# State-space mixer block on one core: pair heads swap row halves in odd batches, biases in 64-column matmuls, scores in quarters

**Profile.** How to read it: one execution, slowest core, us unless ns; L and a number is a source line. 1 busy time by engine, 2 the same in 40 slices (tenths; PEclk the granted TensorE clock), 3 DMA queues, 4 the chain that set the end, 5 groups by cost and what they waited for, 6 DMA issues and landing times.

```text
span 4578.9 us, 138853 instructions
## 1 busy us (share of the span) xinstructions
PE 4428.7 (97%) x50880; PEld 2773.6 (61%) x50880; DVE 3836.3 (84%) x6715; ACT 3169.3 (69%) x7496; POOL 1972.5 (43%) x1676
## 2 busy tenths in 40 slices
PE   1999999999999999999999999999999999999999
PEld 0566666666666666666666656666666666666665
DVE  6788888888888888888888888888888888888886
ACT  3677777677776777776777777777767776767775
POOL 3443444444445444444444444433444344444444
PEclk9999999999999999999999999999999999999999
DMA  4333323333223333223333233332233332333321
GB/s 113 96 120 103 98 68 100 122 113 99 90 74 114 120 108 100 70 92 122 120 99 97 72 102 122 112 100 78 85 115 120 103 99 69 98 122 116 100 89 67
DMA packets 364083, 458.29 MB, mean 100 GB/s; under 512 B 15267, under 2 KB 277667, under 8 KB 362915
## 3 DMA queue, kind: packets, MB, share of 16 engines
q1 hardware_dynamic: 363622, 450.86, 30.8%
HBM read 413.05 MB, written 37.75 MB: 98 GB/s over the span
## 4 chain that ended last, share of the span: by engine, by line
PE 79%; DMA 7%; DVE 6%; issue 4%; SPq 4%; DVEq 0%; ACT 0%; POOL 0%; ACTq 0%; POOLq 0%
PE bank L1076 26%; PE bank L1106 10%; DMA xn<-in_u_dram 7%; PE bank L1248 5%; PE bank L1241 5%; PE bank L1240 5%; PE bank L1127 5%; PE bank L1135 5%; PE bank L1227 4%; PE bank L1176 4%; PE bank L1150 2%; PE bank L1142 2%; DVE ld L839 2%; SPq L331 1%; SPq L348 1%
## 5 line engine op out<-in xcount | busy, mean ns | idle before, releaser
L539 ACT ACTIVATE ld<-ld,gw 128x128 f32<-128x128 f32 x3072 | 935.9, 389 | 43.0 <-POOL ld L466 42.0
L1076 PE MATMUL bank<-x_hi,w_hi 128*128 128x512 f16 x2304 | 877.6, 381 | 17.1 <-DVE x_lo L802 11.8
L1076 PE MATMUL bank<-x_hi,w_lo 128*128 128x512 f16 x2304 | 875.2, 380 | 0.0
L1076 PE MATMUL bank<-x_lo,w_hi 128*128 128x512 f16 x2304 | 875.1, 380 | 0.0
L481 POOL TENSOR_TENSOR state<-state,dec 128x256 f32<-128x256 f32 x256 | 161.7, 632 | 1119.4 <-PE bank L1135 1109.7
L466 POOL TENSOR_SCALAR_AFFINE_SELECT ld<-ld 128x1024 f32<-128x1024 f32 x384 | 429.6, 1126 | 437.9 <-DMA ld<-cum_all 437.9
L839 DVE TENSOR_TENSOR ld<-bank,ld 128x512 f32<-128x512 f32 x768 | 493.1, 684 | 144.4 <-PE bank L1106 144.4
L1106 PE MATMUL bank<-arena 64*64 64x128 f32 x16384 | 565.2, 275 | 0.0
L554 ACT ACTIVATE sig<-bank,scales 128x512 f32<-128x512 f32 x256 | 175.9, 687 | 475.1 <-PE bank L1076 475.1
L488 POOL TENSOR_TENSOR res<-res,bout_bc 128x512 f32<-128x512 f32 x128 | 178.3, 1393 | 750.6 <-DMA res<-in_u_dram 750.6
L1106 PEld LDWEIGHTS bank<-arena 64*64 64x64 f32 x16384 | 441.4, 132 | 96.6 <-issue 64.3
(11 more groups left out here) (164 smaller groups left out, 8951.9 us busy)
## 6 DMA issues: line engine op xcount, KB each, us to landing
ld<-cum_all SPq DMA_DIRECT2D x384, 512.0 KB, 5.1
ecum<-ecum_all SPq DMA_DIRECT2D x256, 256.0 KB
arena<-cum_all SPq DMA_DIRECT2D x128, 512.0 KB, 6.8
xn<-in_u_dram SPq DMA_DIRECT2D x32, 1024.0 KB, 10.4
res<-in_u_dram SPq DMA_DIRECT2D x128, 256.0 KB, 5.6
out_dram<-res SPq DMA_DIRECT2D x128, 256.0 KB, 2.1
arena<-in_w_in_dram SPq DMA_DIRECT2D x4, 1216.0 KB, 9.0
wo<-in_w_out_dram SPq DMA_DIRECT2D x1, 2048.0 KB
```

The costliest lines, as they stand in the source:

```text
L539: e = nc.scalar.activation(v, v, ACT.Exp, bias=gw[:, 2 * i + b, h:h + 1])
L1076: m = mm(bank[:, :], w[:, k, c0:c0 + P], x[:, k, :], start=(k == 0 and i == 0), stop=(k == KD - 1 and i == 2))
```

**Starting point.**

- median of the runs: 4581.74 us
- profiled execution, its own time: 4580.73 us
- span of the profile: 4578.9 us
- TensorE (PE) busy: 4428.7 us, 97%
- TensorE weight loads (PEld) busy: 2773.6 us, 61%
- VectorE (DVE) busy: 3836.3 us, 84%
- ScalarE (ACT) busy: 3169.3 us, 69%
- GpSimd (POOL) busy: 1972.5 us, 43%
- mean granted TensorE clock: 0.996 of full
- chain of waits that ended last: TensorE 79%, DMA 7%, VectorE 6%

**Computes.**

```python
proj = jnp.einsum('bsd,kd->bsk', u, W_in)
z, x, B_raw, C_raw, dd_dt, dd_A, trap_raw, angles = jnp.split(proj, sp, axis=-1)
Bm = _rms(B_raw, Bn_w)[:, :, None, :] + B_bias      # 32 heads, 64 states each
Cm = _rms(C_raw, Cn_w)[:, :, None, :] + C_bias
...
Bm, Cm = (rot(Bm), rot(Cm))                         # rotary rotation by cos, sin of angles
...
def step(h, inp):
    a_t, gb_t, c_t, x_t = inp
    h = a_t[:, :, None, None] * h + x_t[..., None] * gb_t[:, :, None, :]
    y = jnp.einsum('bhpn,bhn->bhp', h, c_t) + D[None, :, None] * x_t
    return (h, y)
...
y = ys.transpose(1, 0, 2, 3) * jax.nn.silu(z)
return jnp.einsum('bsk,dk->bsd', y.reshape(b, s, D_INNER), W_out)
```

**Modification.** The head j of a pair lies in half j of the partitions in even batches and in the other half in odd batches (`rows_of`). Everything that reads or writes by head follows: the score products, the state matmuls, `to_heads`, `rotate`, and the decay factors `dec`. The score products take 32 instead of 64 weight columns, so there are twice as many. `rotate` is four matmuls of 64 weight columns and 256 moving columns instead of one of 128 and 512. `to_heads` has eight matmuls of 64 moving columns instead of four of 128. The state part of the outputs is ordered by head and then batch, odd batches going to the bank dA. All rotations but two use the bank dB; `to_heads` always writes gp1, and stands later in the list.

```diff
+        def rows_of(j, b):
+
+            half = DS * (j ^ (b % 2))
+            return slice(half, half + DS)
...
             def products(it, n):
...
-                            r = slice(DS * j, DS * j + DS)
+                            r = rows_of(j, b)
                             tok = (2 * i + b) * T
-                            for half in range(0, T, T // 2):
-                                m = mm(cbank[j][half:half + T // 2, (2 * q + b) * T:(2 * q + b + 1) * T],
-                                       bh[r, g % 2, q, tok + half:tok + half + T // 2], ch[r, g % 2, q, tok:tok + T],
+                            for part in range(0, T, T // 4):
+                                m = mm(cbank[j ^ b][part:part + T // 4, (2 * q + j) * T:(2 * q + j + 1) * T],
+                                       bh[r, g % 2, q, tok + part:tok + part + T // 4], ch[r, g % 2, q, tok:tok + T],
                                        start=True, stop=True, skip_group_check=True)
...
             def outputs(it, n):
...
-                else:
-                    pe.wait_ge(yc_ok.sem, yc_ok.at(it, n - 2))
+                if n > 1:
+                    pe.wait_ge(yc_ok.sem, yc_ok.at(it, n - 1))
...
-                for b in range(2):
-                    for h in range(HG):
+                for h in range(HG):
+                    for b in range(2):
                         q, j = h // 2, h % 2
                         tok = 2 * i + b
                         rows = slice(HD * h, HD * h + HD)
-                        r = slice(DS * j, DS * j + DS)
-                        m = mm(ybank[i][rows, 256 + b * T:256 + (b + 1) * T], state[r, 2 * g + q, tok, :],
-                               ch[r, g % 2, q, tok * T:(tok + 1) * T], start=True, stop=True, skip_group_check=True)
+                        r = rows_of(j, b)
+                        into = dA[rows, i * T:(i + 1) * T] if b else ybank[i][rows, 256:256 + T]
+                        m = mm(into, state[r, 2 * g + q, tok, :], ch[r, g % 2, q, tok * T:(tok + 1) * T], start=True, stop=True,
+                               skip_group_check=True)
...
             def to_heads(it, g):
...
-                for h in range(HG):
-                    q, j = h // 2, h % 2
-                    m = mm(state_bank(g)[DS * j:DS * j + DS, q * 128:q * 128 + 128].rearrange("p (b d) -> p b d", b=NB),
-                           mh[:, g * HG + h, :], fs[:, :, HD * h:HD * h + HD], start=True, stop=True, skip_group_check=True)
+                into = gp1[:, 0:256].rearrange("p (q b d) -> p q b d", q=2, b=NB)
+                for e in range(2):
+                    for h in range(HG):
+                        q, j = h // 2, h % 2
+                        m = mm(into[rows_of(j, e), q, e::2, :], mh[:, g * HG + h, :], fs[:, e::2, HD * h:HD * h + HD],
+                               start=True, stop=True, skip_group_check=True)
...
             def rotate(it, g, q, which):
...
-                mm(head_bank(g, q, which)[:, :], rot[0:NR, which, 2 * pair:2 * pair + 2, :].rearrange("p j n -> p (j n)"),
-                   trig[0:NR, :], start=True, stop=True).then_inc(rot_mm.sem, 1)
+                into = head_bank(g, q, which)[:, :].rearrange("p (c e t) -> p c e t", c=2, e=2)
+                angles = trig[0:NR, :].rearrange("p (c e t) -> p c e t", c=2, e=2)
+                for e in range(2):
+                    for j in range(2):
+                        m = mm(into[rows_of(j, e), :, e, :], rot[0:NR, which, 2 * pair + j, :], angles[:, :, e, :], start=True, stop=True,
+                               skip_group_check=True)
+                m.then_inc(rot_mm.sem, 1)
...
             def main(it, pre):
...
                     products(it, 2 * g + 1)
                     if g:
-                        to_heads(it, g - 1)
                         pe.wait_ge(fs_ok.sem, fs_ok.at(it, g))
...
                         rotate(it, g + 1, 0, 0)
                         project(gp0, (g + 1) * P).then_inc(x_mm.sem, 1)
-                        rotate(it, g + 1, 0, 1)
                     elif pre:
                         turn_u(n, 0)
+                    if g:
+                        pe.wait_ge(gate_ok.sem, gate_ok.at(it, g + 1))
+                        to_heads(it, g - 1)
+                    if g + 1 < NG:
+                        rotate(it, g + 1, 0, 1)
                     outputs(it, 2 * g + 1)
                     products(it, 2 * g + 2)
```

More of the change, by code:

```diff
@@ L201, in decay, with feat_bank @@
             return ld[:, k] if k < LD_SLOTS - 2 else ld_late[:, k - (LD_SLOTS - 2)]
-        banks = [ctx.enter_context(nc.psum_tensor(f"bank{i}", [P, TOK], F32)) for i in range(8)]
-        gp0, gp1, dA, dB, cA, cB, y0, y1 = banks
+        banks = [ctx.enter_context(nc.psum_tensor(f"bank{i}", [P, TOK], F32)) for i in range(4)]
+        gp0, gp1, cA, cB = banks
+        four = ctx.enter_context(nc.psum_tensor("four", [P, 4 * TOK], F32))
+        y0, y1, dA, dB = (four[:, k * TOK:(k + 1) * TOK] for k in range(4))
         cbank, ybank = (cA, cB), (y0, y1)
-        xt_bank = (gp0, gp1, dA, dB)
+        xt_bank = (gp0, gp1, dB, gp0)
         def head_bank(g, q, which):
[L210 to L216, removed]
+            return dA if g == 0 and which else dB
+        def feat_bank(g):
+            return gp1 if g == NG - 1 else gp0
+        def rows_of(j, b):
+            half = DS * (j ^ (b % 2))
+            return slice(half, half + DS)
         def col(name, i=0, rows=slice(0, P)):
@@ L249, in mixer @@
         we_ok, gdt_ok, hm_ok, hm_mm, gw_ok = count("we_ok", 1), count("gdt_ok", 1), count("hm_ok", 1), count("hm_mm", 1), count("gw_ok", 1)
-        dend_ok, dend_mm, dec_ok = count("dend_ok", 1), count("dend_mm", 1), count("dec_ok", 2)
+        dend_ok, dend_mm, dec_ok = count("dend_ok", 1), count("dend_mm", 1), count("dec_ok", 4)
         sq_ok, ms_mm, ms_ln, rms_ok, bcn_ok = count("sq_ok", 1), count("ms_mm", 1), count("ms_ln", 1), count("rms_ok", 1), count("bcn_ok", 1)
@@ L476, in main @@
                     pool.wait_ge(y_mm.sem, y_mm.at(it, 2 * g + 2))
-                    pool.wait_ge(dec_ok.sem, dec_ok.at(it, 2))
+                    pool.wait_ge(dec_ok.sem, dec_ok.at(it, 4))
                     pool.wait_ge(state_ok.sem, state_ok.at(it, g + 1 - NG))
@@ L602, in main @@
                     act.wait_ge(h_mm.sem, h_mm.at(it, g))
-                    nc.scalar.activation(fs[:, :, :], gp0[0:NF, :].rearrange("p (b c) -> p b c", b=NB),
+                    nc.scalar.activation(fs[:, :, :], feat_bank(g)[0:NF, :].rearrange("p (b c) -> p b c", b=NB),
                                          ACT.Copy).then_inc(fs_ok.sem, 1)
@@ L706, in tables @@
                 for j in range(2):
-                    r = slice(DS * j, DS * j + DS)
-                    nc.scalar.activation(dec[r, :, :], gp1[r, 0:NB * NH].rearrange("p (b q j) -> p b q j", b=NB, j=2)[:, :, :, j],
-                                         ACT.Exp).then_inc(dec_ok.sem, 1)
+                    for e in range(2):
+                        r = rows_of(j, e)
+                        nc.scalar.activation(dec[r, e::2, :], gp1[r, 0:NB * NH].rearrange("p (b q j) -> p b q j", b=NB, j=2)[:, e::2, :, j],
+                                             ACT.Exp).then_inc(dec_ok.sem, 1)
                 act.wait_ge(share.sem, share.at(n, 7))
@@ L836, in scores @@
                 dve.wait_ge(exp_ok.sem, exp_ok.at(it, n))
-                for j in range(2):
-                    v = decay(n).rearrange("p (q j) t -> p j q t", j=2)[:, j]
-                    m = nc.vector.tensor_tensor(v, cbank[j][:, :].rearrange("p (q t) -> p q t", q=2), v, ALU.mult)
+                tiles = decay(n).rearrange("p (q j) (b t) -> p q (j b) t", j=2, b=2)
+                for bank, v in ((cA, tiles[:, :, 0::3, :]), (cB, tiles[:, :, 1:3, :])):
+                    m = nc.vector.tensor_tensor(v, bank[:, :].rearrange("p (q j t) -> p q j t", q=2, j=2), v, ALU.mult)
                 m.then_inc(s_mul.sem, 1)
@@ L849, in combine @@
                     dve.wait_ge(ysum_ok.sem, ysum_ok.at(it, g))
-                nc.vector.tensor_tensor(yc[:, half], ybank[i][:, 256:512], ecum[:, g % 2, half], ALU.mult).then_inc(t1_ok.sem, 1)
+                step = 256 + (1 - i) * TOK + i * T
+                start = i * TOK + 256
+                inter = four[:, start:start + 2 * step].rearrange("p (b c) -> p b c", b=2)[:, :, 0:T]
+                nc.vector.tensor_tensor(yc[:, half].rearrange("p (b t) -> p b t", b=2), inter,
+                                        ecum[:, g % 2, half].rearrange("p (b t) -> p b t", b=2), ALU.mult).then_inc(t1_ok.sem, 1)
                 dve.wait_ge(t1_ok.sem, t1_ok.at(it, n))
@@ L857, in update_state @@
                 s = state[:, 2 * g:2 * g + 2].rearrange("p q b d -> p (q b d)")
-                nc.vector.tensor_tensor(s, state_bank(g)[:, 0:256], s, ALU.add).then_inc(state_ok.sem, 1)
+                nc.vector.tensor_tensor(s, gp1[:, 0:256], s, ALU.add).then_inc(state_ok.sem, 1)
             def hidden(it, j):
```

(52 more changed lines are left out.)

**Effect.** Change in run time: +1.7%.

The changed kernel takes 4657.92 us (median of 4 runs, 4656.93 to 4671.12) against 4581.60 us before: 76 us more, ratio 1.0173, 95% interval 1.0155 to 1.0191. The profiled execution took 4656.93 us, its span is 4655.0 us.

The account below looks back on a forecast made before the run. TensorE, busy 97% of the span, was taken to bound the kernel; 4582 - 110 (state outputs) + 80 (divisions) + 50 (`to_heads`) + 20 (rotations) gave about 4625 us, range 4520 to 4900.

Parts of the forecast that it names:

- the one on the score products: Score products doubled to 64 records: with eight array pieces at once the stage stays at 0.86 us, adding nothing; held likelier.
- a floor of issue: Score products: if records cannot start closer than 24 ns, 0.7 us added 512 times, about 360 us; no chance given.
- The saving in the state outputs: State outputs: eight array pieces at once instead of four halve 0.43 us, 0.21 us saved 512 times, 110 us less.
- The changes of division: 64-column rotations among full-width stages: 13 changes per group instead of 10, four more per iteration, 0.1 us each, about 80 us.
- 20 more for the rotations: Rotations: two weight loads per piece of the array add about 20 us.
- `to_heads`: New head states, 16 records with half the columns: 110 us more if weight loads set the distance, otherwise nothing; half taken, 50 us.
- The waits of the shared bank dB: Rotations: each waits for VectorE on the head before; about 1 us of slack, so they cost little.

**Why the prediction was right, and which step missed.**

The forecast was 4625 us, slower, in a range from 4520 to 4900; the time is 4657.9. The side was right, the size 33 us short, and the largest term that it did not have is the main cause of the loss. That the side came out as forecast is in part luck: the changed kernel without that term, with the same instructions for TensorE but 1.7 MB less of data loaded per pass, took 4591.0 us, 8 us above the kernel before on the same chip (4583.0), where the forecast's own terms add up to 40.

**The main cause: TensorE waits for its own instructions.** Once in each pass of the loop it stops in the middle of the second score outputs, with no semaphore to wait for, and the stage takes 1.9 us longer. Its instructions arrive by DMA in packets of 16 KB, and the changed kernel needs 607 of them instead of 446. One packet comes while 2.3 MB of decay factors fill all 16 DMA engines (share 1.06 to 1.10); it lands 0.37 us after the stage has begun, and TensorE goes on 1.4 us after that (medians). With 1.7 MB of that data cut and TensorE's instructions unchanged, the packet landed 1.6 us ahead of the stage, and the kernel took 4591.0 us instead of 4657.9: 67 of the 76 us. The other part of the cause is the density of the instructions. The kernel before gets a packet at the same place, 2.06 us after the stage has begun, and does not stop: it begins 178 matmul records from the landing of the packet at the head of the pass to the landing of this one, the changed kernel 212. With its score products in quarters and nothing else changed these are 233, and it gets the stall, 40.8 us of waiting for issue, and takes 4600.4 us. With the products of the changed kernel back in halves they are 177, and the stall is gone, at 4615.0 us, though the packet lands 1.10 us after the start of the stage. How many instructions TensorE still holds when a packet is late, no trace shows. The Trainium skill, in Runtime: NRT & Kernel Launch, Instruction fetch mechanics, describes a FIFO that is refilled in blocks of 16 KiB through a DMA queue of the sequencer, and calls its cost mostly hidden. The size of the packets agrees; that the cost is hidden does not hold here. The same section of the Trainium skill says that a taken branch whose target is not among the instructions at hand forces a fetch before execution goes on; the loop's branch was the same in the run with less data, and the stall was gone, so the branch alone is not the cause here.

**The step that failed** is the one on the score products, which the change cuts into quarters, 64 records instead of 32: "With eight pieces at once the stage stays at 0.86 us". The 64 records do start over 0.86 us, 14 ns apart. What the step left out is that records have to be fetched: 21,504 more of them came with 2.64 MB more in the instruction queue (9.95 against 7.31 MB), 123 bytes for each with its weight load, so one packet of 16 KB lasts for some 130. The prediction looked at how fast the array takes instructions, and had no term for where they come from. Its rival for the same step, a floor of issue, was put at about 5050 us; its own terms (4582 + 80 + 50 + 20 + 360) give 5092, and both lie outside its range.

**The saving in the state outputs**, forecast at 110 us by running eight 64x32 pieces at once instead of four, was real: 132 us (292.3 to 160.2 from start to start). With the products back in halves it is 90 (202.6), so eight pieces give 90, and 42 come with the quarters, most of them (35) from the change of division that goes between two stages. The 110 itself had a slip: it halves 0.43 us, where the rows that it names give 0.37, which makes 95 us, near the 90 measured. The Trainium skill, TensorEngine Tiling (Array Packing), Key Properties, says that different tiles can load weights and multiply in parallel, and that changing the tiling mode drains the engine; the rows here agree with both, with the first by 14 instead of 27 ns between records, with the second by 0.31 instead of 0.22 us from the last projection to a stage of 64 columns.

**The changes of division** (how many rows and columns of the array a matmul takes), forecast at 80 us, and 20 more for the rotations: measured 46 in the projections, 21 in the transposes, 52 in the rotations, together 119 us. Each is about 0.1 us as forecast, but the term was too small because a rotation of 64 columns also starts its successor later: 0.34 us to the next projection instead of 0.23. With rotations of full width, and nothing else changed back, their stages fell from 340 to 279 us; the whole kernel took 4624.2 us, since the wait for instructions moved to another stage and grew from 52 to 76 us.

**`to_heads`** (the new state of each head), with twice the records of half the columns, put at 50 us extra, cost nothing: 149.3 against 152.0 us. Sixteen records of 64 columns start 31 ns apart ((0.69 - 0.228)/15), so the weight loads do not set the distance. That it cost nothing is in part the work of its new neighbour: with the rotation behind it at full width the same stage took 168.0 us.

**The score products**, put at no change, cost 35 us; the 360 us of an issue floor did not come. Together: 119 + 35 + 59 for the stall, less 132, less 12 for the shared features and `to_heads`, and 9 in the rest, is 78; the stages of the trace differ by 77.

**The waits of the shared bank dB** (each rotation waits until VectorE has emptied it) were said to cost little: 0.6 us in the changed kernel, which is right there. With the rotations at full width and the products in halves they were 12.8 us, so the slack is not large.

**What to carry to other kernels.**

Before splitting matmuls in a long unrolled list, count the bytes of instructions as well as the columns: here a wait put down to "issue" in the middle of a stage, at the same place in every pass, was a fetch that came late. Look at what the DMA queues carry ahead of it: 1.7 MB less there took the stall away, 1.2 MB less behind it did nothing. Packing small matmuls on more pieces of the array pays only if neighbours have the same division; here about 0.1 us at each border (119 us) ate nearly all of 132 us.

**What the runs showed of the hardware that was not expected.**

Eight pieces of 64x32 took fp32 records 14 ns apart for 64 records on end, twice as fast as four pieces of 64x64 (27 ns).

After some of the stalls the clock fell. In 7 of the 31 passes of the changed kernel (in one of them after a wait of 4.85 us ahead of the score products) the granted clock was 0.50, that is the lower of the two levels, for some 3.4 us, from about the moment that TensorE resumed or up to 1.3 us later. Stretches of one such pass (us, busy time of PE, PEld, DVE, ACT and POOL, granted clock, DMA share, GB/s), the first with the stall in it:

```profile
424.20:426.10 1.90, 0.31 (x7) 0.04 (x5) 0.77 (x2) 1.60 (x3) 0.00 (x0) 1.00 1.04 344
427.40:430.70 3.30, 3.30 (x73) 2.60 (x73) 1.31 (x3) 1.88 (x6) 3.11 (x3) 0.50 1.06 391
430.80:434.10 3.30, 3.30 (x30) 1.50 (x27) 3.22 (x7) 1.25 (x5) 3.22 (x4) 1.00 0.38 133
```

The stages in the slow stretch, on the timeline:

```profile
427.03 1.75 PE L1237 MATMUL bank<-arena,feat_t 128*97 128x128 f32 x8
428.71 1.96 PE L1114 MATMUL bank<-arena 64*32 64x128 f32 x64
430.60 0.47 PE L1180 MATMUL four<-trig_h,rot 98*64 98x256 f16 x4
```

The 64 score records took 1.96 us here against 1.14 in a group without a stall. Over the run, the shared features and the score products were 6 and 5 us longer than with 1.7 MB less of data ahead of the fetch, where neither the stall nor, after the start of the program, the low clock came; 2 of the 5 are waits for issue. So the stall costs more than its own length: 59 us of standing and some 9 of slower work.
